# Expert gates broadcast by DMA through HBM instead of a spread on TensorE

### What is the reference?

```python
x_in = silu_bn(einsum('bchw,oc->bohw', x, w1))          # 256 -> 128 channels
tokens = x_in as [N, 128]
probs = softmax(tokens @ router_w.T + router_b)
topw, topi = top_k(probs, 2); topw = topw / sum(topw)
wd = zeros((N, 4)).at[arange(N)[:, None], topi].set(topw)
ye = silu_bn(einsum('nc,eoc->neo', tokens, ew[:, :, :, 1, 1]))
out_moe = einsum('neo,ne->no', ye, wd)
return silu_bn(einsum('bchw,oc->bohw', out_moe, w3)) + x  # 128 -> 256 channels
```

### What was edited?

The weights of a pair are turned in float32, written to a scratch in HBM by four small DMAs, and read back by one DMA a chunk that writes the chunk's four gate rows to all 128 partitions (8 KB on each, 1 MB in all). The spread on TensorE, its 0/1 matrix and the split into three parts are gone. The four experts have a PSUM bank each; Silu, multiply and add work in place there. Half of the `x_hi` copy moves from ScalarE to GpSimd. The x ring grows from 8 to 12 pieces, the output ring shrinks from 8 to 4, token slots grow from 5 to 7, and the gates, tokens and x are made two steps further ahead. The loop over chunks is written out with plain chunk numbers. Cut to its core (both `high_x` take one half of the channels):

```diff
-PERIOD = 10
-RING = PERIOD * CHUNK // PIECE
-TOK_SLOTS = 5
-LEAD = 6
+X_PIECES = 12
+OUT_PIECES = 4
+TOK_SLOTS = 7
+GATE_SLOTS = 4
+PAIR_SLOTS = 2
+LEAD = 8
-              ["second", "gap", "weight", "rest", "low", "turned_gates"]]
+              ["second", "gap", "weight", "turned_gates"]]
-        y = sb("y", [P, E, CHUNK])
+        gates = sb("gates", [P, GATE_SLOTS, E, CHUNK])
-        gate_parts = sb("gate_parts", [P, BLOCKS, BLOCK], BF16)
-        gates_T = sb("gates_T", [P, PAIRS, HALF], BF16)
-        select = sb("select", [P, QUARTERS * E, P], BF16)
+        weight = sb("weight", [P, BLOCKS, BLOCK])
+        weight_T = sb("weight_T", [P, PAIR_SLOTS, HALF])
-        ps_y = ctx.enter_context(nc.psum_tensor("ps_y", [P, 2, CHUNK], F32))
-        ps_gate = ctx.enter_context(nc.psum_tensor("ps_gate", [P, 2, CHUNK], F32))
+        ps_y = ctx.enter_context(nc.psum_tensor("ps_y", [P, E, CHUNK], F32))
+        gates_dram = nc.dram_tensor("gates_dram", [PAIR_SLOTS, 2, E, CHUNK], F32, kind="Internal").ap()
...
+            def gates_to_rows(n):
+                slot = n // 2 % PAIR_SLOTS
+                sp.wait_ge(gate_step, made(n, "turned_gates"))
+                if n >= 2 * PAIR_SLOTS:
+                    for m in (n - 2 * PAIR_SLOTS, n - 2 * PAIR_SLOTS + 1):
+                        sp.wait_ge(gates_in[m % GATE_SLOTS], 16 * (m // GATE_SLOTS + 1))
+                for q in range(QUARTERS):
+                    at = q % 2 * HALF
+                    sp.dma_start(gates_dram[slot, q // 2, :, at:at + HALF],
+                                 weight_T[q * BLOCK:q * BLOCK + E, slot]).then_inc(gates_out, 16)
+            def gates_to_all(n):
+                sp.wait_ge(gates_out, 16 * QUARTERS * (n // 2 + 1))
...
+                if n >= GATE_SLOTS:
+                    sp.wait_ge(mix_step, count(n - GATE_SLOTS, MIX_STEPS, MIX_MUL[E - 1]))
+                row = gates_dram[n // 2 % PAIR_SLOTS, n % 2].rearrange("e c -> (e c)").rearrange("(a c) -> a c", a=1)
+                sp.dma_start(gates[:, n % GATE_SLOTS].rearrange("p e c -> p (e c)"),
+                             row.to_broadcast([P, E * CHUNK])).then_inc(gates_in[n % GATE_SLOTS], 16)
...
+            by_step = [(last_chunk(k) + 3.2, piece, k) for k in range(n_pieces)]
+            for n in range(0, n_chunks, 2):
+                by_step += [(n - 2, gates_to_rows, n), (n - 1.6, gates_to_all, n), (n - 1.5, gates_to_all, n + 1)]
+            for _, issue, k in sorted(by_step, key=lambda at: at[0]):
+                issue(k)
...
         def _(pool):
+            def high_x(n):
...
+                    nc.gpsimd.tensor_copy(x_hi[:, n % 2, 1], x_ring[:, 1, x_place(n)]).then_inc(x_hi_made[1], 1)
...
         def _(act):
-                    nc.scalar.activation(x_hi[:, o % 2], x_ring[:, :, place(o)], ACT.Copy).then_inc(x_hi_made, 1)
+                    nc.scalar.activation(x_hi[:, n % 2, 0], x_ring[:, 0, x_place(n)], ACT.Copy).then_inc(x_hi_made[0], 1)
-            def high_gates(i, o, n):
-            def middle_gates(i, o, n):
-                    if has_before(n, 1):
-                        act.wait_ge(mix_step, count(i, o - 1, MIX_STEPS, MIX_MUL[e]))
-                    nc.scalar.activation(y[:, e], ps_y[:, e % 2], ACT.Silu, bias=shift[:, 1 + e:2 + e])\
+                    nc.scalar.activation(ps_y[:, e], ps_y[:, e], ACT.Silu, bias=shift[:, 1 + e:2 + e])\
                         .then_inc(y_made, 1)
...
         def _(dve):
-                elif name == "rest":
-                elif name == "low":
             def mul(n, e):
-                    dve.wait_ge(gate_spread, count(i, o, E, e + 1))
-                    where = acc[:, 0] if e == 0 else ps_gate[:, bank(o, e)]
-                    nc.vector.tensor_tensor(where, y[:, e], ps_gate[:, bank(o, e)], ALU.mult).then_inc(mix_step, 1)
+                    if e == 0:
+                        dve.wait_ge(gates_in[n % GATE_SLOTS], 16 * (n // GATE_SLOTS + 1))
+                    dve.wait_ge(y_made, count(n, E, e + 1))
+                    where = acc[:, 0] if e == 0 else ps_y[:, e]
+                    nc.vector.tensor_tensor(where, ps_y[:, e], gates[:, n % GATE_SLOTS, e], ALU.mult).then_inc(mix_step, 1)
...
         def _(pe):
             def expert(n, e):
-                    if e >= 2 or has_before(n, 1):
-                        pe.wait_ge(y_made, count(i, o, E, e - 1))
+                    if n >= 1 and e < E - 1:
+                        pe.wait_ge(mix_step, count(n - 1, MIX_STEPS, MIX_MUL[0] if e == 0 else MIX_ADD[e]))
+                    if n >= 1 and e == E - 1:
+                        pe.wait_ge(mix_lo_made, count(n - 1, 1, 1))
-            def spread(i, o, n, e):
+            def step(s):
+                expert(s, 0)
+                expert(s, 1)
+                output(s - 2, 0)
+                expert(s, 2)
+                router(s + 5)
+                expert(s, 3)
+                output(s - 2, 1)
+                conv(s + 6)
```

More of the change, by code:

```diff
@@ L1 @@
 from contextlib import ExitStack
-from math import lcm
 import concourse.bass as bass
@@ L95, in moe_conv_kernel @@
     CO = C2 // P
-    PARTS = 3
     NBN = 1 + E + CO
@@ L133, in moe_conv_kernel @@
         w3_raw = sb("w3_raw", [P, CO, C])
-        ew_raw = sb("ew_raw", [P, E, C * TAPS])
+        ew_raw = gates[:, :, :, :].rearrange("p s e c -> p (s e c)")[:, 0:E * C * TAPS]\
+            .rearrange("p (e r) -> p e r", e=E)
         rw_raw = sb("rw_raw", [E, C])
@@ L183, in moe_conv_kernel @@
         GW = BLOCKS * E
-        logits_copy, rank, weight, rest = (
-            ps_gating[:, k * GW:(k + 1) * GW].rearrange("p (b e) -> p b e", e=E) for k in range(4))
+        logits_copy, rank = (
+            ps_gating[:, k * GW:(k + 1) * GW].rearrange("p (b e) -> p b e", e=E) for k in range(2))
         diff, beats = (
-            ps_gating[:, k * GW:(k + E) * GW].rearrange("p (b e f) -> p b e f", e=E, f=E) for k in (4, 4 + E))
-        second = ps_gating[:, (4 + 2 * E) * GW:(4 + 2 * E) * GW + BLOCKS]
+            ps_gating[:, k * GW:(k + E) * GW].rearrange("p (b e f) -> p b e f", e=E, f=E) for k in (2, 2 + E))
+        second = ps_gating[:, (2 + 2 * E) * GW:(2 + 2 * E) * GW + BLOCKS]
         both_hi = router_both[:, :].rearrange("p (q c) -> p q c", q=QUARTERS)[:, :, 0:E]
@@ L205, in moe_conv_kernel @@
         w_ready = sem("w_ready")
-        x_loaded = [sem(f"x_loaded{n}") for n in range(RING)]
-        out_free = [sem(f"out_free{n}") for n in range(RING)]
-        x_hi_made = sem("x_hi_made")
+        x_loaded = [sem(f"x_loaded{n}") for n in range(X_PIECES)]
+        out_free = [sem(f"out_free{n}") for n in range(OUT_PIECES)]
+        x_hi_made = [sem(f"x_hi_made{k}") for k in range(KC)]
         x_lo_made = sem("x_lo_made")
@@ L216, in moe_conv_kernel @@
         tanh_made = sem("tanh_made")
-        part_made = sem("part_made")
+        gates_out = sem("gates_out")
+        gates_in = [sem(f"gates_in{n}") for n in range(GATE_SLOTS)]
         logits_copied = sem("logits_copied")
@@ L261, in made, with count, pairs @@
[L261 to L276, removed]
+            return 0 <= n < n_chunks
+        def count(o, each=1, plus=0):
+            return each * o + plus
+        def pairs(o, each=1, plus=0):
+            return each * (o // 2) + plus
@@ L278, in pieces_of, with made, side_made, x_place @@
+        def made(o, name):
+            return pairs(o, len(GATE_OPS), GATE_AT[name])
+        def side_made(o, name):
+            return pairs(o, len(SIDE_OPS), SIDE_AT[name])
         def pieces_of(o):
[L280 to L285, removed]
+            return sorted({o * CHUNK // PIECE, (o * CHUNK + CHUNK - 1) // PIECE})
+        def x_place(o):
+            at = o % X_CHUNKS * CHUNK
@@ L286, in place, with out_place, run_steps, load @@
             return slice(at, at + CHUNK)
-        def run_steps(engine, step, lead_in):
+        def out_place(o):
+            at = o % OUT_CHUNKS * CHUNK
+            return slice(at, at + CHUNK)
+        def run_steps(step, lead_in):
             for s in range(-LEAD, 0):
-                lead_in(0, s, s)
+                lead_in(s)
             for s in range(n_chunks + LAG):
-                step(s // PERIOD, s % PERIOD, s)
+                step(s)
         @block.sync
         def _(sp):
-            def load(image, k):
-                ring = k % RING * PIECE
+            def load(k):
+                ring = k % X_PIECES * PIECE
@@ L299, in load @@
                 off = k % pieces_per_image * PIECE
-                sp.dma_start(x_ring[:, :, ring:ring + PIECE], x_v[image, :, :, off:off + PIECE])\
-                    .then_inc(x_loaded[k % RING], 16)
-            load(0, 0)
+                sp.dma_start(x_ring[:, :, ring:ring + PIECE], x_v[k // pieces_per_image, :, :, off:off + PIECE])\
+                    .then_inc(x_loaded[k % X_PIECES], 16)
+            load(0)
             with nc.allow_non_contiguous_dma(reason="batch norm parameters, once"):
@@ L313, in _, with store @@
```

(194 more changed lines are left out.)

256 lines of the change are left out of this document (70 added, 186 removed).

### What did one profiled run look like?

The page is one execution under the profiler, slowest core; times in us unless marked ns, Lnnn a source line. Parts: engine busy times, 40 slices in busy tenths (PEclk is TensorE's granted clock), DMA queues, the critical chain, the costliest instruction groups (busy, mean ns, idle before and its releaser), DMA issues.

```text
span 2838.3 us, 50563 instructions
## 1 busy us (share of the span) xinstructions
PE 2795.6 (98%) x14409; PEld 2064.3 (73%) x14409; DVE 2672.6 (94%) x6036; ACT 2621.7 (92%) x5003; POOL 2110.2 (74%) x1615
## 2 busy tenths in 40 slices
PE   5999999999999999999999999999999999999998
PEld 4777777777777777777777777777777777777775
DVE  5999999999999999999999999999999999999997
ACT  5999999999999999999999999999999999999997
POOL 4777777777777777777777777777777777777775
PEclk9999999999999999999999999999999999999999
DMA  3444444444444444444444444444444444444443
GB/s 112 149 149 155 153 154 151 149 155 153 156 150 149 153 154 156 151 149 153 155 155 152 149 149 149 149 149 149 151 155 154 155 149 149 156 153 155 149 149 112
DMA packets 179227, 425.33 MB, mean 150 GB/s; under 512 B 14213, under 2 KB 14601, under 8 KB 178953
## 3 DMA queue, kind: packets, MB, share of 16 engines
q1 hardware_dynamic: 178952, 422.11, 44.6%
HBM read 212.36 MB, written 209.72 MB: 149 GB/s over the span
## 4 chain that ended last, share of the span: by engine, by line
PE 98%; DVE 1%; issue 0%; ACT 0%; SPq 0%; DMA 0%; POOLq 0%; POOL 0%; DVEq 0%; ACTq 0%
PE ps_y L781 39%; PE ps_out L781 20%; PE ps_tok L781 19%; PE ps_gate L835 13%; PE ps_logits L806 3%; PE ps_logits L804 3%; DVE ps_gate L699 0%; DVE tok_lo L689 0%; DVE mix_lo L712 0%; DVE w_scaled L581 0%; DMA rw_raw<-in_L_conv_router_w_dram 0%; POOLq L113 0%; DVE wT_lo L588 0%; DVE bn_scale L575 0%; DVE ps_gate L706 0%
## 5 line engine op out<-in xcount | busy, mean ns | idle before, releaser
L410 POOL TENSOR_TENSOR out_ring<-out_ring,x_ring 128x1024 f32<-128x1024 f32 x400 | 962.5, 2406 | 326.1 <-ACT out_ring L517 321.5
L499 ACT ACTIVATE y<-ps_y,shift 128x512 f32<-128x512 f32 x1600 | 1058.7, 693 | 1.6 <-PE ps_y L781 0.7
L402 POOL TENSOR_TENSOR x_lo<-x_ring,x_hi 128x1024 fp32r<-128x1024 f32 x400 | 964.9, 2412 | 11.4 <-ACT x_hi L444 11.4
L699 DVE TENSOR_TENSOR ps_gate<-y,ps_gate 128x512 f32<-128x512 f32 x1200 | 826.8, 689 | 80.5 <-PE ps_gate L835 79.6
L781 PE MATMUL ps_y<-tok_hi,wT_hi 128*128 128x512 f32 x1600 | 697.5, 436 | 0.4 <-ACT y L499 0.4
L835 PE MATMUL ps_gate<-gates_T,select 128*128 128x256 bf16 x3200 | 627.3, 278 | 4.0 <-DVE acc L706 3.3
L781 PE MATMUL ps_y<-tok_lo,wT_hi 128*128 128x512 f32 x1600 | 628.8, 393 | 0.0
L781 PE MATMUL ps_y<-tok_hi,wT_lo 128*128 128x512 f32 x1600 | 627.7, 392 | 0.0
L517 ACT ACTIVATE out_ring<-ps_out,shift 128x512 f32<-128x512 f32 x800 | 554.1, 693 | 5.6 <-PE ps_out L781 5.6
L706 DVE TENSOR_TENSOR acc<-ps_gate,acc 128x512 f32<-128x512 f32 x800 | 548.5, 686 | 0.1
L835 PEld LDWEIGHTS ps_gate<-gates_T,select 128*128 128x128 bf16 x3200 | 184.5, 98 | 438.4 <-issue 323.8
(11 more groups left out here) (75 smaller groups left out, 4252.1 us busy)
## 6 DMA issues: line engine op xcount, KB each, us to landing
x_ring<-in_x_dram SPq DMA_DIRECT2D x320, 640.0 KB, 5.2
out_dram<-out_ring SPq DMA_DIRECT2D x320, 640.0 KB, 3.6
ew_raw<-in_L_conv_ew_dram SPq DMA_DIRECT2D x1, 2304.0 KB, 10.6
w_raw<-in_L_conv_w_dram SPq DMA_DIRECT2D x2, 128.0 KB, 10.8
bn_v<-in_L_conv_bn_v_dram SPq DMA_DIRECT2D x1, 0.5 KB
bn_v<-in_L_conv_ebn_v_dram SPq DMA_DIRECT2D x1, 2.0 KB
bn_v<-in_L_conv_bn_v_dram SPq DMA_DIRECT2D x1, 1.0 KB
bn_g<-in_L_conv_bn_g_dram SPq DMA_DIRECT2D x1, 0.5 KB
```

Of the source, the lines that this page charges most:

```text
L402: nc.gpsimd.tensor_tensor(x_lo[:, o % 2], x_ring[:, :, place(o)], x_hi[:, o % 2].bitcast(F32), ALU.subtract).then_inc(x_lo_made, 1)
L410: nc.gpsimd.tensor_tensor(out_ring[:, :, place(o)], out_ring[:, :, place(o)], x_ring[:, :, place(o)], ALU.add).then_inc(res_added, 1)
L499: nc.scalar.activation(y[:, e], ps_y[:, e % 2], ACT.Silu, bias=shift[:, 1 + e:2 + e])\
L699: nc.vector.tensor_tensor(where, y[:, e], ps_gate[:, bank(o, e)], ALU.mult).then_inc(mix_step, 1)
```

### How long did it take before?

| | |
|---|---|
| time, median of 3 | 2839.08 us |
| the profiled execution: its own time / span | 2840.0 us / 2838.3 us |
| PE busy | 2795.6 us (98%) |
| DVE busy | 2672.6 us (94%) |
| ACT busy | 2621.7 us (92%) |
| POOL busy | 2110.2 us (74%) |
| DMA queue q1, share of 16 engines | 44.6%, 422.11 MB |
| HBM read / written | 212.36 MB / 209.72 MB |
| granted TensorE clock, all slices | 0.9 or more of full speed |

### What was expected?

The step was put at 6.55 us, between VectorE (6.45 us) and the transfers (at worst 6.8 us); 400 x 6.55 plus 65 us of start and end is 2685 us, range 2615 to 2800.

### Did it help?

New time over old: 1.065, so slower.

The changed kernel takes 3023.78 us (median of 4 runs, 3021.75 to 3025.78) against 2839.55 us before: ratio 1.065, 95% interval 1.063 to 1.067. It is 6.5% slower, 184 us or 0.46 us in each of 400 chunk steps, where 2685 us were forecast.

The account below looks back on a forecast made before the run.

Parts of the forecast that it names:

- TensorE sets the end before: TensorE, busy 98% of the span, loses 627 us of gate spread; a step could take 6.0 us instead of 6.95.
- VectorE is close behind with 6.45 us a step: VectorE's work of about 6.6 us a step loses 0.15 us for two small gate operations a pair, leaving 6.45.
- The step then takes 6.55 us: Each of 400 chunk steps was put at 6.55 us, between VectorE's 6.45 and the transfers.
- GpSimd gets 0.8 us for the copy: GpSimd's added copy of 512 elements was allowed 0.8 us, giving GpSimd 6.1 us a step.
- transfers need 5.8 us a step, at worst 6.8: Transfers grow from 2.9 to 5.8 us a step with the gate broadcast; queueing behind the scratch write makes 6.8 at worst.
- The way to slower, at 0.08: 128 HBM reads of one 8 KB row run at half rate: transfers 8.7 us a step, about 3550 us; slower 0.08.

### Why was the prediction wrong?

The main cause of the loss is a wait, not work. The gates no longer need PSUM banks, so each expert has its own bank and is worked on in place, and the sum of four experts comes to lie in expert 3's bank. Expert 3 of the next chunk then has to wait on TensorE until VectorE has made the low mix from it (the low part of the sum, for the three-matmul product). That closes a circle: low mix, expert 3, second output product, convolution, token Silu and copy, Silu 0 and 1, first output Silu, high mix, low mix. It takes 7.42 us by the changed kernel's timeline, and the step takes 7.41; before, with TensorE full, the step took 6.96. The numbers that show it: the order of two operations swapped, so that the output product runs ahead of expert 3, brings 3023.8 us down to 2839.9; the same swap with GpSimd's copy also undone gives 2750.6 against 3018.0 with the copy undone alone, 0.67 us a step, the length of one output product; and the kernel before with only that wait added takes 3333.5 us (a single run) instead of 2840.2, more than the circle alone explains, because in every second step VectorE makes the low mix only after it has turned the router's logits, for which TensorE must first run its whole list, and that way round is longer still.

Point by point:

- *TensorE sets the end before, and the 0.9 to 1.0 us a step that spreading the gates costs it go, so that it could run a step in 6.0 us.* Right in the main. In the changed kernel's timeline it goes from expert 3 of one step to the last router matmul of the next, all its work of a step, in 6.2 us (1508.11 to 1514.33). Its busy time fell from 2795.6 to 2501.3 us, but it stood idle for 474 us before expert matmuls.
- *VectorE is close behind with 6.45 us a step.* Right as a size: with the output product moved ahead and the copy undone its busy time is 2612.7 us, 6.5 a step, and the kernel ran at 6.7. But it did not set the changed kernel's time.
- *The step then takes 6.55 us, between VectorE's work and the transfers.* This is the step that failed; measured were 7.41 us. It took the longest list of work for the step, as if the lists ran freely beside each other. The prediction weighed the engines' work and the transfers, and never followed what the new PSUM layout makes TensorE wait for. The diff shows it: expert 3 waits for the low mix of the chunk before, and the output product and the convolution stand behind it. The trace of the kernel before held the lengths from which 7.4 us could have been added up. Even with the output product moved ahead and the copy undone, the shortened circle sets the step, at 6.7 us.
- *GpSimd gets 0.8 us for the copy and takes 6.1 us a step.* The copy is 0.61 us long, 0.76 from its start to the next operation's. The work was sized right, and the copy costs the changed kernel next to nothing (3018.0 us without it). But once the output product runs ahead of expert 3, GpSimd's round trip through ScalarE takes 6.95 us, and the copy then costs 89 us (2839.9 against 2750.6).
- *With the gates, transfers need 5.8 us a step, at worst 6.8.* About right in size, and without effect. The engines were busy for 75.0% of 3020 us, 5.7 us a step: 3.2 for the loads and stores, put at 2.9, and 2.5 for the gates, put at 2.9. Without the gate transfers of nearly all chunks the kernel takes 3026.1 us, the same.
- *The way to slower, at 0.08: the 128 reads of the same 8 KB row run at half the rate of other transfers, 3550 us.* It did not happen; they took 2.5 us a megabyte against 3.2. The outcome was on the slower side for another reason, and 0.08 was too low a chance for that side.

What stays open: the wait itself was not taken away cleanly. With the sum written to SBUF it was gone, but the low mix grew from 0.68 to 2.03 us and the kernel took 3196.4 us. In-place experts with a PSUM bank of their own for the sum were not tried, nor were the ring sizes, the longer lead and the written-out loop taken back one by one. The kernel before with the wait added rests on one run.

### What carries over to other kernels?

When a change reuses a buffer, write down for each new wait which operation releases it and what stands behind the waiting one in the same in-order list, and follow that path until it comes back to itself; its length, from start to start in the old trace, divided by the number of steps it spans, is a floor for the step just as an engine's work is. An operation that must wait for the previous round belongs behind those that needn't: here moving one product ahead of the wait was worth 184 us. A chain of waits that shows one engine at 37% can be one of several paths of the same length, and only taking it away tells.

### What did the runs show of the hardware?

A VectorE operation with both operands in SBUF and GpSimd's operations shut each other out. A subtraction on VectorE with one operand in PSUM takes 681 ns beside a busy GpSimd; with both operands in SBUF it takes 2030 ns. The timeline of the kernel with the sum in SBUF:

```profile
1507.18 2.39 POOL L414 TENSOR_TENSOR x_lo<-x_ring,x_hi 128x1024 fp32r<-128x1024 f32 x1
...
1508.08 2.04 DVE L688 TENSOR_TENSOR mix_lo<-acc,mix_hi 128x512 fp32r<-128x512 f32 x1
```

GpSimd's operation ends at 1509.57 and VectorE's at 1510.12, 0.55 us later, about the time between two starts of such operations (0.60 us). It had started 1.5 us before GpSimd's end and looks as if it got nowhere until GpSimd was done. At the end of the same run, where GpSimd stands idle around it, the same subtraction takes 0.69 us:

```profile
3161.61 0.69 DVE L688 TENSOR_TENSOR mix_lo<-acc,mix_hi 128x512 fp32r<-128x512 f32 x1
...
3163.48 2.40 POOL L422 TENSOR_TENSOR out_ring<-out_ring,x_ring 128x1024 f32<-128x1024 f32 x1 [2.88 <-ACT out_ring L511]
```

The other way round, GpSimd's `part_sum` of 32 elements has a mean of 706 ns in this kernel and 252 ns in the changed one: one that starts at 1501.50, beside a low mix that ends at 1502.10, ends at 1502.21. The Trainium skill, "SBUF — State Buffer", section "SBUF: two separate sides", says that a VectorE operation with two SBUF inputs and a GpSimd operation that reads SBUF take one port pair in turn, each for its whole length; the trace agrees, with 2030 ns beside GpSimd against 681 ns with one operand in PSUM and 690 ns with GpSimd idle.

A broadcast of 8 KB from HBM to all 128 partitions kept the 16 DMA engines busy for about 2.5 us. A megabyte of ordinary loads and stores cost them 0.421 x 3022/400 = 3.2 us a chunk, in smaller rows of 2.5 KB, so reading the same row 128 times was no slower.
